# Normalised rows with a constant in their last feature, laid out by token parity, in a fused attention and expert block

**Profiler page.** How to read it: one execution, slowest core, us unless ns; L and a number is a source line. 1 busy time by engine, 2 the same in 40 slices (tenths; PEclk the granted TensorE clock), 3 DMA queues, 4 the chain that set the end, 5 groups by cost and what they waited for, 6 DMA issues and landing times.

```text
span 1424.7 us, 42213 instructions
## 1 busy us (share of the span) xinstructions
PE 1369.3 (96%) x14349; PEld 954.5 (67%) x14349; DVE 1069.9 (75%) x2394; ACT 976.1 (69%) x1796; POOL 760.0 (53%) x1796
## 2 busy tenths in 40 slices
PE   4999999999999999999999999999999999999996
PEld 2457667677677766767767676776776776677664
DVE  3677877877777787887787787788778778778742
ACT  1467676777777777777777777777777777777662
POOL 2455555555555555555555555555555555555331
PEclk9899999999999999999999999999999999999996
DMA  2222222222212212222221221221222222122100
GB/s 64 63 63 64 47 57 64 52 48 64 60 43 61 64 45 57 64 49 51 64 58 43 63 63 46 57 64 46 54 64 55 46 63 63 44 60 58 33 7 6
DMA packets 108042, 76.07 MB, mean 53 GB/s; under 512 B 56389, under 2 KB 107846, under 8 KB 108010
## 3 DMA queue, kind: packets, MB, share of 16 engines
q1 hardware_dynamic: 108010, 75.65, 22.7%
HBM read 51.52 MB, written 24.06 MB: 53 GB/s over the span
## 4 chain that ended last, share of the span: by engine, by line
PE 91%; issue 3%; DMA 2%; SPq 1%; DVE 1%; ACT 1%; POOL 1%; POOLq 0%; DVEq 0%; ACTq 0%
PE o_bank L415 17%; PE exp_bank L399 12%; PE m L641 9%; PE max_bank L384 8%; PE m L454 5%; PE m L587 4%; PE m L519 4%; PE m L424 4%; PE m L566 4%; PE m L509 4%; PE m L426 3%; PE m L554 3%; PE m L464 2%; PE m L494 2%; PE m L634 2%
## 5 line engine op out<-in xcount | busy, mean ns | idle before, releaser
L819 DVE TENSOR_REDUCE neg_max<-max_bank 125x4 f32<-125x1000 f32 x512 | 612.0, 1195 | 53.9 <-PE max_bank L384 43.1
L666 ACT ACTIVATE probs<-exp_bank 125x1000 f32<-125x1000 f32 x512 | 513.0, 1002 | 143.0 <-PE exp_bank L399 142.7
L415 PE MATMUL o_bank<-probs,v_aug 125*32 125x250 f32 x4096 | 273.4, 380 | 0.0
L399 PE MATMUL exp_bank<-q_stack,k_stack 51*125 51x250 bf16 (+1 forms) x2048 | 219.4, 293 | 6.4 <-issue 4.1
L384 PE MATMUL max_bank<-k_stack,q_stack 48*125 48x250 bf16 x2048 | 198.3, 271 | 5.9 <-DMA k_stack<-k_parts 4.2
L1011 POOL TENSOR_TENSOR st<-st,minus_half 125x2 f32<-125x2 f32 (+1 forms) x192 | 175.6, 915 | 15.1
L399 PEld LDWEIGHTS exp_bank<-q_stack,k_stack 51*125 51x125 bf16 (+1 forms) x2048 | 97.6, 131 | 102.5 <-issue 78.5
L415 PEld LDWEIGHTS o_bank<-probs,v_aug 125*32 125x32 f32 x4096 | 118.8, 110 | 66.3 <-issue 32.5
L1043 POOL TENSOR_TENSOR z_parts<-z_rest,z_parts 128x500 bf16<-128x500 f32 x64 | 68.4, 1068 | 168.8 <-DVE z_parts L853 168.8
L1025 POOL TENSOR_TENSOR sh_parts<-neg_max,one 125x16 bf16<-125x16 f32 x128 | 27.6, 216 | 227.7 <-DVE neg_max L819 225.7
L641 PE MATMUL m<-x_rows,w_sb 128*128 128x250 f32 x512 | 145.7, 408 | 1.5 <-ACT x_rows L730 0.8
(11 more groups left out here) (113 smaller groups left out, 2455.1 us busy)
## 6 DMA issues: line engine op xcount, KB each, us to landing
x_in<-x SPq DMA_DIRECT2D x64, 187.5 KB
k_parts<-z_parts SPq DMA_DIRECT2D x128, 93.8 KB, 3.0
k_stack<-k_parts SPq DMA_DIRECT2D x128, 93.8 KB
k_stack<-k_parts SPq DMA_DIRECT2D x128, 62.5 KB
q_parts<-z_parts SPq DMA_DIRECT2D x64, 93.8 KB, 2.4
q_stack<-q_parts SPq DMA_DIRECT2D x128, 46.9 KB
q_stack<-shift_parts SPq DMA_DIRECT2D x256, 5.9 KB
q_stack<-q_parts SPq DMA_DIRECT2D x128, 31.2 KB
```

What stands on the lines that cost most here:

```text
L399: last = pe.matmul(exp_bank[0:P, m, kt * NT:(kt + 1) * NT], k_stack[k][at:at + rows, side, pair, kt * P:(kt + 1) * P], q_stack[k][at:at + ...
L415: last = pe.matmul(o_bank[32 * j:32 * j + 32, side * NT:(side + 1) * NT], v_aug[k][:, side * R + kt, head, :], probs[:, head, kt, :], star ...
L666: act.activation(probs[:, head:head + 2].rearrange("p h k q -> p h (k q)"), exp_bank[0:P, :, 0:R * NT], ACT.Exp, scale=SCALE).then_inc(exp ...
L819: dve.tensor_reduce(neg_max[:, side].rearrange("p r (m g) -> p m r g", g=PAIRS)[:, :, :, pair], max_bank[0:P, :, 0:R * NT].rearrange("p m ...
```

**Timings so far.**

| what | value |
|---|---|
| profiled execution's own time; span | 1426.53 us; 1424.7 us |
| TensorE (PE) busy; its granted clock | 1369.3 us, 96%; 0.987 of full speed |
| VectorE, ScalarE, GpSimd busy | 1069.9, 976.1, 760.0 us |
| score and probability matmuls (L384, L399, L415), sum of their lines | 691.1 us |
| experts' first product (L641) | 145.7 us over 512 instructions |
| router (L494), second value product (L486), second scores (L509), their keys (L464) | 39.8, 35.4, 65.1, 40.8 us |
| GpSimd power of a norm (L1011): six and two groups a row | 1331 and 707 ns each |
| four windows of 22 us from 600 us: PE, DVE, ACT, POOL busy, mean | 21.68, 17.00, 15.95, 12.62 us |

**Computes.**

```python
x_origin, x_emap, x_lbp = split(x, 3, axis=1)                # 250 tokens each
def cross_attn(xa, xb):                                      # 8 heads of 8 features
    xa, xb = layernorm(xa) * ln_g + ln_b, layernorm(xb) * ln_g + ln_b
    q, k, v = xa @ Wq.T + bq, xb @ Wk.T + bk, xb @ Wv.T + bv
    return concat_heads(softmax(q @ k.T / 8) @ v) @ Wo.T + bo
h = cross_attn(x_origin, x_emap) + cross_attn(x_origin, x_lbp)
y = layernorm(h)                                             # second attention, one head
q, k, v = y @ Wq2.T + bq2, y @ Wk2.T + bk2, y @ Wv2.T + bv2
mask = (q[:, 0] != 0) & (k[:, 0] != 0)                       # by row
h = h + where(mask, softmax(q @ k.T / 8), 0) @ v @ Wo2.T + bo2
z = layernorm(h)                                             # 32 experts of 16 hidden units
e = argmax(z @ router_w.T + router_b)
out = h + relu(relu(z @ W1[e] + b1[e]) @ W2[e] + b2[e])
```

**Modification.** A normalised row sums to zero, so its last feature is the negative sum of the others. The kernel stores a constant in that place and folds both the last feature and the bias into the weights when it starts; gain and bias of the first norm go into the weights as well. A token pair is then turned at once to (token parity, 64 features) x 125 columns on all 128 partitions. First projections, values and router use block-diagonal weights on that layout; second scores and the experts use either half of the partitions (parity 0: rows 0 to 63, parity 1: 64 to 127). The experts' mask is a bfloat16 product of its own. Row means of the second and third norm come from one more weight column. The two sides of the first attention are summed in the output product. Some steps go from VectorE to GpSimd, the order in all engines is new, and there is an eighth stage (G) for the output. The diff, cut to its core:

```diff
-STAGES = "NABCDEF"
+STAGES = "NABCDEFG"
...
-            def transpose_tiles(dst, src, n):
-
-
-                pe.transpose(dst[0:2 * D, 0:P], src[:, 0:2, :].rearrange("p r c -> p (r c)"), id32[0:P, 0:P])
-                for r in range(1, n):
-                    last = pe.transpose(dst[0:D, r * P:(r + 1) * P], src[:, r, :], id32[0:P, 0:P])
-                return last
+            def pair_turn(dst, src):
+                return pe.transpose(dst[0:R * D, 0:P], src.rearrange("p r c -> p (r c)"), id32[0:P, 0:P])
+
+            def shift_turn(side, dst):
+                pe.matmul(dst[0:SHROWS, 0:P], sh_parts[:, side].rearrange("p r m a g -> p (r m a g)"), id16[0:P, 0:P],
+                          start=True, stop=True).then_inc(shT_ready[side], 1)
+
+            def expert_in(i, banks):
+
+                for c in range(2):
+                    units = slice((2 * i + c) * 128, (2 * i + c + 1) * 128)
+                    at = slice(c * P, (c + 1) * P)
+                    for r in range(R):
+                        pe.matmul(m[:, banks[r], at], mask_w[D * r:D * r + D, units], one_hotT[D * r:D * r + D, :],
+                                  start=True, stop=False, skip_group_check=True)
+                    for r in range(R):
+                        last = pe.matmul(m[:, banks[r], at], w1_sb[D * r:D * r + D, units], x3P[D * r:D * r + D, :],
+                                         start=False, stop=True, skip_group_check=True)
+                last.then_inc(hid_ready[i], 1)
...
+                    pe.matmul(m1[:, 0:P], qkv_w[:, 0].rearrange("p r c -> p (r c)"), x1P[:, 0, :], start=True, stop=True)
+                    pe.matmul(m1[:, P:3 * P], qkv_w[:, 1].rearrange("p r c -> p (r c)"),
+                              x1P[:, 1:3, :].rearrange("p s c -> p (s c)"), start=True, stop=True).then_inc(z_ready, 1)
...
+                    for r in range(R):
+                        last = pe.matmul(m[:, 1 + r, 0:P], a2_sb[D * r:D * r + D, :], x2P[D * r:D * r + D, :],
+                                         start=True, stop=True)
+                    last.then_inc(qk2_ready, 1)
...
+                    pe.matmul(m2[0:P, 0:R * V2], x2P[:], v2_w[:].rearrange("p r c -> p (r c)"),
+                              start=True, stop=True).then_inc(v2_ready, 1)
...
+                    for r in range(R):
+                        last = pe.matmul(m[0:P, 2 * r, 0:NT], x2P[D * r:D * r + D, :],
+                                         qk2[D * r:D * r + D].rearrange("p r c -> p (r c)"), start=True, stop=True)
+                    last.then_inc(scores2_ready, 1)
...
+                    pe.matmul(m0[0:P, 0:R * EXPERTS], x3P[:], router_w[:].rearrange("p r c -> p (r c)"),
+                              start=True, stop=True).then_inc(logits_ready, 1)
...
+                    for s in range(SIDES):
+                        last = pe.matmul(m1[0:P, s * 128:(s + 1) * 128], x1P[:, 1 + s, :],
+                                         qkv_w[:, 2].rearrange("p r c -> p (r c)"), start=True, stop=True)
+                    last.then_inc(v_ready, 1)
...
+                    pe.matmul(m0[:, 0:P], one_hot[:].rearrange("p r i e -> p (r i e)"), id16[0:P, 0:P],
+                              start=True, stop=True).then_inc(ohT_ready, 1)
...
+                    for s in range(3):
+                        last = pair_turn(m1[:, s * P:(s + 1) * P], xn1[:, s * R:(s + 1) * R, :])
+                    last.then_inc(x1P_ready, 1)
...
-                pool.tensor_tensor(xn[:], xc[:], st[:, 4].unsqueeze(2).to_broadcast([P, groups, D]),
+                pool.tensor_tensor(xn[:, :, 0:D - 1], xc[:, :, 0:D - 1], st[:, 4].unsqueeze(2).to_broadcast([P, groups, D - 1]),
                                    ALU.mult).then_inc(ln["normed"], 1)
...
+                if on("F"):
+                    pool.wait_ge(h2_ready, f + 1)
+                    center_with_column(ln3, h2[(k - 6) % BUFS], xc3, sq3, f)
+                    norm_scale(ln3, xc3, xn3, st3, R, f, x3P_ready)
                 if on("A"):
-
+                    pool.wait_ge(z_rest_ready, a + 1)
+                    pool.tensor_tensor(z_parts[:, :, 1, :], z_rest[:], one[:].unsqueeze(2).to_broadcast([128, 1 + SIDES, P]),
+                                       ALU.mult).then_inc(z_mid, 1)
                     pool.wait_ge(z_mid, a + 1)
-                    pool.tensor_tensor(z_parts[:, 2:4, :], z_rest[:], z_parts[:, 1:5:3, :], ALU.subtract).then_inc(z_low, 1)
+                    pool.tensor_tensor(z_parts[:, :, 2, :], z_rest[:], z_parts[:, :, 1, :], ALU.subtract).then_inc(z_low, 1)
...
+                    center_with_column(ln2, h1, xc2, sq2, d)
+                if on("N"):
+                    norm_scale(ln1, xc1, xn1, st1, 3 * R, n, x1P_ready)
+                if on("D"):
+                    norm_scale(ln2, xc2, xn2, st2, R, d, x2P_ready)
```

More of the change, by code:

```diff
@@ L42 @@
 UNITS = SIDES * HEADS
+SLOTS = UNITS // 2
 PAIRS = HEADS // 2
@@ L281, in weight, with has_next @@
             return w_sb[:, lo:hi]
+        def has_next(n):
+            return not (isinstance(n, int) and n + 1 == BATCH)
         block = ctx.enter_context(nc.Block())
@@ L332, in iteration @@
                     wait(sp, z_low, a + 1)
[L333 to L337, removed]
+                    for r in range(R):
+                        sp.dma_start(zd[:, :, :, r * P:(r + 1) * P].rearrange("s a d c -> d (s a) c"),
+                                     z_parts[D * r:D * r + D].rearrange("p s a c -> p (s a) c")).then_inc(parts_stored, 16)
@@ L338, in iteration @@
+                if on("N") and has_next(n):
                     wait(sp, ln1["centered"], n + 1)
                     load_x(n + 1)
+                if on("G"):
+                    wait(sp, y_ready, g + 1)
+                    sp.dma_start(ys[g] if isinstance(g, int) else ys[bass.ds(g, 1)].squeeze(0), y_sb[:]).then_inc(y_stored, 16)
                 if on("A"):
                     wait(sp, parts_stored, a * (16 * PARTS_DMAS) + 16 * PARTS_DMAS)
[L342 to L351, removed]
+                    for term in range(2):
+                        load_terms(term, (k - 1) % BUFS)
@@ L402, in exp_pair, with pv @@
                 last.then_inc(exp_scores[pair], 1)
[L404 to L409, removed]
+            def pv(q, c, k):
+                side, half = q // 2, q % 2
+                wait(pe, exp_done[(4 * q + 3) % HEADS // 2], unit_count(4 * q + 3, c))
+                if q == 0:
                     wait(pe, v_taken, c + 1)
@@ L611, in keep_busy @@
-            def keep_busy(j, count, a):
-                if count and j >= 1:
-                    pe.wait_ge(z_rest_ready, a + 1)
-                if count and j >= 4:
-                    pe.wait_ge(v_taken, a + 1)
-                for _ in range(count):
+                    pe.wait_ge(later_set, N_LATER)
+                if isinstance(t, int) and t == 2:
+                    pe.matmul(m2[:], fold[:, 1].rearrange("p m c -> p (m c)"), w1_raw[:], start=True, stop=True).then_inc(w1_ready, 1)
+                if isinstance(t, int) and t == 3:
+                    pe.wait_ge(w1_taken, 1)
@@ new lines, in iteration @@
+                if on("G"):
+                    wait(pe, outT_taken, g + 1)
+                    pe.transpose(m0[0:P, 0:R * D], outT[:], id32[:]).then_inc(out_ready, 1)
+                if on("C"):
+                    wait(pe, sh_low[1], c + 1)
+                    if on("E"):
+                        wait(pe, x2P_taken, e + 1)
+                    shift_turn(1, m2)
+                keep_busy(t, 0, b, e)
+                scores(1)
+                if on("D"):
+                    pv(3, d, kd)
@@ new lines, in iteration @@
+                keep_busy(t, 1, b, e)
+                scores(2)
+                if on("E"):
+                    wait(pe, qk2_taken, e + 1)
+                    pe.matmul(m2[0:P, 0:R * V2], x2P[:], v2_w[:].rearrange("p r c -> p (r c)"),
+                              start=True, stop=True).then_inc(v2_ready, 1)
+                if on("D"):
+                    wait(pe, o_taken, d + 1)
+                    if on("A"):
+                        wait(pe, z_rest_ready, a + 1)
+                    for r in range(R):
+                        for side in range(SIDES):
+                            at = (r * SIDES + side) * 128
+                            last = pe.transpose(m1[0:P, at:at + 128], o_sb[:, side, r * P:(r + 1) * P], id32[:])
+                    last.then_inc(oT_ready, 1)
@@ new lines, in iteration @@
+                if on("F"):
+                    wait(pe, x3P_taken, f + 1)
+                    pe.matmul(m0[0:P, 0:R * EXPERTS], x3P[:], router_w[:].rearrange("p r c -> p (r c)"),
+                              start=True, stop=True).then_inc(logits_ready, 1)
+                keep_busy(t, 3, b, e)
+                scores(4)
+                if on("C"):
+                    pv(1, c, kc)
+                if on("D"):
+                    wait(pe, o_normed, d + 1)
+                    if on("E"):
```

(115 more changed lines are left out.)

953 lines of the change are left out of this document (432 added, 521 removed).

**Effect.** The kernel now needs 3.6% more time.

The changed kernel takes 1478.12 us (four runs, 1473.78 to 1484.50) against 1427.15 us: the ratio is 1.0355 (95% interval 1.0321 to 1.0389). It is 51 us slower, where 142 us less was forecast.

What follows compares the result with a forecast made beforehand. TensorE was taken to bound the kernel: 4.2 us of savings counted as 3.5, less 1.2 us of new waits, net 2.3 us over 64 batches, 147 us, less 5 us returned, gave 1285 us (1230 to 1350).

Steps and rivals of the forecast that it cites:

- whatever TensorE sheds there is shed from the end until another wait takes over: Steady iteration of about 21 us: TensorE, busy 96% of the span, sets the time, so its savings shorten the run.
- VectorE's 75%: Steady iteration: VectorE fills only 75% of about 21 us, so it leaves room for TensorE's savings.
- GpSimd's powers: Two GpSimd powers, 1.33 and 0.71 us, stand between the first output and the last turns; part of 1.2 us returned.
- 1.2 us of new waits: TensorE, each iteration: charge for GpSimd's split behind the third norm, its two powers and tighter softmax waits.
- the turns: TensorE turns of normalised rows: five of ten vanish, at 0.21 to 0.29 us each, about 1.2 us an iteration.
- The router and second value products: TensorE: merged router and second-value products lose two passes each, 0.55 us an iteration.
- The value products: TensorE: value products fall from eight passes to four of 0.14 us each, 0.55 us an iteration.
- the row halves: TensorE matmuls on alternating row halves should run side by side, in second scores and experts.
- second scores and their keys: TensorE, second scores and their keys on row halves: 0.7 us saved an iteration.
- the experts' first product: TensorE, experts on row halves: forecast for the experts as a whole, from 2.28 us to about 1.6 us.
- GpSimd's order: Strongest way to slower: GpSimd's order delays the stored parts, TensorE waits 3 us an iteration; with serial row halves, about 1445 us.
- the extra stage and set-up: Start and end of the kernel: the extra stage and longer set-up return 5 us.

**Why the prediction was wrong.**

**The main cause.** The kernel sends each batch's first projections, split into parts, and the row maxima (the shift rows) through DRAM, and the next iteration's first scores wait for them. That path starts at an iteration's first scores and ends at the next one's: it is closed, so no iteration can be shorter than it is. In the kernel before it had room: the last rows were loaded 15.6 us after the first scores of an iteration of 21.0 us. The change lengthened it behind the store of the parts until it took 20.9 us at TensorE's full clock, as long as an iteration had been. So TensorE's savings became waiting: a steady iteration took 21.18 us instead of 20.97. With two changes together (the loads read copies of the first batch's rows and so wait for no store, and the query rows are loaded without their repeat), the same matmuls, on other data, ran at 18.23 us an iteration and 1289.6 us in all, against 1478.1 us for the change as it stands. The path, with what hangs on it, costs 189 us. A GpSimd step of 0.89 us added to the path cost 127 us, while 2.3 us at the same place in the kernel before cost 11.5 us.

**The step that failed: "whatever TensorE sheds there is shed from the end until another wait takes over".** The forecast looked for the other wait among the engines (VectorE's 75%, GpSimd's powers, the softmax) and set it at 1.2 us. It did not add up the path through SyncE and DMA, since TensorE hardly waited for it in the kernel before (1.2 us in all). Short waits do not show how much room there is. Adding the path up from SyncE's timeline would have given about 17.4 us (an estimate: the load issued at 15.6 us, and the 1.8 us that such a load takes to land in the changed kernel), a floor already near the 18.7 us an iteration that the forecast came to (21 less 2.3).

**What lengthened the path.** Three terms, none of them in the sum. First, the store of the parts: in the parity layout a row is 250 bytes instead of 500, and two stores of 140.6 KB stand in place of three of 93.8 KB; the median landing time of one went from 2.4 and 3.0 us to 4.3 us, and the time from the first issue to the first load from a median of 4.4 to 5.2 us. The Trainium skill, page "DMA: Bandwidth & Descriptors", section "Specifications", gives 512 bytes as the smallest transfer for full rate; both sizes lie below it. That the row size alone made the difference was not tried.

Second, the query loads read one part several times through a leading repeated dimension: such a load took 0.63 to 0.77 us to issue, against 0.29 to 0.42 us in the kernel before, and four of them stand ahead of the shift rows' store in SyncE's queue. Third, that store then took 2.8 to 3.1 us to the load behind it, against 1.9 us. Loading the query rows without the repeat took 133 us off the change, by the second term and part of the third (2.3 us were left). The rest of the third goes with the store itself, which the change also cut into rows of 250 bytes: the other side's shift rows, stored with no stack load ahead of them, took 2.14 us from store to load (626.38 to 628.52) against 1.30 us before (633.71 to 635.01), and issuing such a store took 0.62 instead of 0.30 us. The Trainium skill, page "DMA: Bandwidth & Descriptors", section "Rules for kernel authors", says that a leading zero-stride broadcast of c copies confines a DMA to at most c of the 16 engines; here c is 3 or 2 in those loads. That would fit the late landing of what is queued behind them (the shift rows needed 3.2 us to land right behind the stack loads, in the run whose loads waited for no store but kept the repeat, and 1.5 us in the change as it stands), but no run here shows the single engines.

**The clock.** The forecast named no loss of clock. After a gap of 2.65 us TensorE came back at a granted clock that fell to 0.50, its 1.2 GHz level, and the start of the closed path, which is mostly TensorE work, took 5.2 instead of 4.1 us. That happened in 29 of 60 iterations, and in 51 of 61 with the GpSimd step of 0.89 us added to the path; it followed none of the 17 gaps under 1.5 us, but not every longer one. So a longer path makes longer gaps, more of them bring the lower clock, and that makes the path longer again: 0.89 us added cost 2.0 us an iteration. The Trainium skill, page "TensorE: Matmul & The Clock Gate", section "HAM oscillation — how this bites in real kernels", describes this in another kernel: a wait for a DMA throttles TensorE, and the next block starts cold. The windows here agree for these 29 iterations.

**TensorE's savings: right in the net, in part by luck.** Net 2.3 us an iteration were forecast (3.5 us of work, less 1.2 us of new waits), and 2.74 us appeared in the run with both changes to the loads. But the two terms were both too large, and their errors cancel. That run has no new waits: from 500 to 800 us TensorE is busy for 99.3% of the time, against 98.6% in the kernel before. So some 2.6 us of work went (an estimate from these shares: 20.7 us an iteration busy before, 18.1 us after), and not 3.5. The term furthest off is the turns: counted from starts they fell from 1.27 us an iteration to 0.86, which is 0.4 us and not 1.2, because the sum took their busy times, and turns overlap. The router and second value products gave 0.25 us and not 0.55 (0.94 to 0.69). The value products came near (0.92 to 0.44), and so did the row halves: second scores and their keys went from 1.51 to 0.94 us, the experts' first product from 1.90 to 1.33, by 0.57 us each where 0.7 were forecast, which fits halves that run partly side by side. The 1289.6 us of that run lie 5 us from the forecast's 1285 us, which was the time of TensorE's work and not that of the kernel; this, too, is in part luck, since an iteration gave 0.44 us more than forecast and the start took more back.

**GpSimd's order, the way to slower that the forecast named: the wait was right, its reason mostly not.** It foresaw that the parts would be delayed until TensorE waits 3 us an iteration, at about 1445 us (its own terms, 0.6 us and 3 in place of 1.2 us over 64 batches, add up to about 1439). TensorE waited 2.1 us. But at full clock the store was issued 5.9 us after the first scores, against 6.1 us in the kernel before; the delay came behind it, and not from row halves or GpSimd. Putting the split earlier in VectorE's and GpSimd's order did help, by 74 us, because every step on a closed path counts, until the other side's shift rows, ahead of the parts' store in SyncE's queue, stood in its place.

**Start and end: mis-sized.** For the extra stage and set-up 5 us were forecast. Up to the ninth load of the input the change lost 28.6 us, and behind the last load 10.9 us. In the run with both changes to the loads these were 14.2 and 0.1 us, so more than half of this, too, was the path.

**What to carry to other kernels.**

Before work is taken off the engine that bounds, follow each transfer that one iteration stores and the next one loads, from issue to landing, and add it up round to its start: that sum is a floor under the iteration, whatever the busy shares say, and its room is what the change can bring. Count in it the queue that issues the transfers, since a small store behind eight loads waits for all eight. A layout that is better for the matmuls should be priced on its transfers as well: row length, repeats in the source, and the number and order of issues.

**What the runs showed of the hardware.**

Idleness next to a busy stretch costs twice: 2.65 us without work were followed by 5.2 us of work at a mean granted clock of 0.67 (windows of 0.71, 0.50 and 0.77). Yet a gap of 2.47 us one iteration later brought no loss; in the changed kernel the lower clock followed 29 of the 43 gaps over 1.5 us and none of the 17 shorter ones. A load whose source repeats a part took 0.63 to 0.77 us of SyncE's issue time, and a plain one of the same size 0.29 to 0.42 us. A store of 11.7 KB in rows of 250 bytes took 0.62 us to issue and 2.14 us to the load behind it, one of the same size in rows of 500 bytes 0.30 and 1.30 us. A VectorE step on 125 x 2 elements went from 350 to 878 ns on average when only GpSimd's work was made longer: where it was long, it ended together with the GpSimd instruction that ran beside it. What couples the two was not tried.
